# Forty record scatters of a graph network kernel, moved from its counting stage to later stages

### What is the reference?

```
edge_index = jnp.stack([src, dst])
h = jnp.maximum(_layernorm(x, axis=-1), 0.0)
x = x + _L0_gnn_ref(h, W1, b1, W2, b2, edge_index)             # out = segment_sum(h[s] * norm, d), twice
h = jnp.maximum(_layernorm(x, axis=-1), 0.0)
x = x + _L1_gnn_ref(h, edge_index, edge_attr_2, ...)
...
# _L1_gnn_ref
messages = h_fwd[src] * direction[:, 0:1] + h_rev[src] * direction[:, 1:2]
scores = leaky_relu(jnp.einsum('ef,hf->eh', messages, attn_forward[0]))
exp_scores = jnp.exp(scores - scores.max(axis=0, keepdims=True))
norm = exp_scores / (segment_sum(exp_scores, dst)[dst] + 1e-10)
out = [segment_sum(messages * norm[:, hd:hd + 1], dst) for hd in range(H)]
```

### What does the change do?

The counting stage issues no scatters of records. The calls of later stages ask for more: both normalisations 16 for 12, the projections without bias 18 for 16, the split 12 for 8, each of the two passes over the table 91 for 88. Those calls and the unchanged ones add up to 270 of 287 before the edge layer, whose call takes what is left.

```diff
@@ normalise: gpsimd
-                scatter_records(pool, records, 12)
+                scatter_records(pool, records, 16)
@@ project: gpsimd
-                scatter_records(pool, records, 4 if biased else 16)
+                scatter_records(pool, records, 4 if biased else 18)
@@ adjacency: gpsimd
             for n in range(PLAIN_TURNS * SLOTS, G):
                 group(n, n % SLOTS)
-                scatter_records(pool, records, 2)
                 landed(n)
@@ gcn_pass: gpsimd
-            scatter_records(pool, records, 88)
+            scatter_records(pool, records, 91)
@@ split_scaled: gpsimd
-            scatter_records(pool, records, 8)
+            scatter_records(pool, records, 12)
```

### What did one profiled run look like?

The page is one execution under the profiler, slowest core; times in us unless marked ns, Lnnn a source line. Parts: engine busy times, 40 slices in busy tenths (PEclk is TensorE's granted clock), DMA queues, the critical chain, the costliest instruction groups (busy, mean ns, idle before and its releaser), DMA issues. The chain is left out here.

```text
span 4139.4 us, 77150 instructions
## 1 busy us (share of the span) xinstructions
PE 2893.4 (70%) x28223; PEld 2498.7 (60%) x28223; DVE 3296.5 (80%) x5805; ACT 2707.9 (65%) x5587; POOL 1342.1 (32%) x1116
## 2 busy tenths in 40 slices
PE   1214444436882566554699996999969999769997
PEld 1113223224452344333699986999968999669997
DVE  4996777744434788876799996999969999699998
ACT  1226666651003555542699995999949999579997
POOL 1777888877665777760000000000000000000000
PEclk9997676668995666765799997999979999789999
DMA  8223232216632222231022211121111122102122
GB/s 303 28 28 37 28 37 29 17 9 146 166 92 57 53 54 54 54 48 37 11 66 62 61 36 46 48 79 45 56 43 46 50 69 64 41 14 80 47 64 64
DMA packets 327212, 245.31 MB, mean 59 GB/s; under 512 B 83400, under 2 KB 315082, under 8 KB 325834
## 3 DMA queue, kind: packets, MB, share of 16 engines
q1 hardware_dynamic: 243348, 187.18, 15.4%
q0 software_dynamic: 78944, 29.73, 7.5%
q10 hardware_dynamic: 4566, 23.91, 1.4%
HBM read 212.41 MB, written 28.32 MB: 58 GB/s over the span
## 5 line engine op out<-in xcount | busy, mean ns | idle before, releaser
L462 POOL DMA_INDIRECT table<-adj_value,adj_cell x392 | 625.7, 1596 | 218.2 <-issue 145.5
L762 DVE TENSOR_SCALAR_CACHE_REDUCE adj_same<-adj_rows,adj_key 128x1792 bf16<-128x1792 f32 (+1 forms) x392 | 457.8, 1209 | 140.4 <-PE adj_ps_c L535 80.2
L535 PE MATMUL adj_ps_c<-adj_pair,adj_same 128*128 128x2 bf16 x2940 | 130.6, 166 | 488.7 <-DVE adj_same L762 178.9
L1053 POOL DMA_INDIRECT l_row<-node_rows,l_rec x416 | 419.6, 1009 | 134.4 <-issue 126.5
L1599 PE MATMUL g3a_ps<-g_parts,g3a_pos 128*128 128x195 bf16 x2500 | 429.1, 249 | 40.1 <-DVE g3a_side L1705 38.9
L1599 PE MATMUL g1a_ps<-g_parts,g1a_pos 128*128 128x195 bf16 x2500 | 428.9, 249 | 37.6 <-DVE g1a_side L1705 36.2
L1599 PE MATMUL g2a_ps<-g_parts,g2a_pos 128*128 128x195 bf16 x2500 | 429.3, 249 | 36.2 <-DVE g2a_side L1705 34.6
L1599 PE MATMUL g0a_ps<-g_parts,g0a_pos 128*128 128x195 bf16 x2500 | 429.0, 249 | 34.6 <-DVE g0a_side L1705 33.1
L535 PEld LDWEIGHTS adj_ps_c<-adj_pair,adj_same 128*128 128x128 bf16 x2940 | 125.1, 103 | 542.0 <-issue 516.1
L1066 PE MATMUL l_ps<-l_value,l_hot 128*128 128x260 f32 x832 | 329.0, 554 | 162.4 <-DVE l_acc L1234 91.7
L1601 PE MATMUL g2a_ps<-g_parts,g2a_side 128*128 128x195 bf16 x2500 | 429.1, 248 | 0.0
(11 more groups left out here) (417 smaller groups left out, 7174.3 us busy)
## 6 DMA issues: line engine op xcount, KB each, us to landing
gcn_cols<-table SPq DMA_DIRECT2D x24, 1600.0 KB, 8.2
g_cols<-table SPq DMA_DIRECT2D x32, 1024.0 KB, 5.4
adj_rows<-key_rows SPq DMA_DIRECT2D x28, 896.0 KB
table<-zeros ACTq DMA_DIRECT2D x8, 2512.5 KB, 27.0
g_cols<-table SPq DMA_DIRECT2D x16, 1152.0 KB, 5.9
g_cols<-table SPq DMA_DIRECT2D x24, 768.0 KB, 4.7
g_er<-er_rows SPq DMA_DIRECT2D x64, 256.0 KB, 3.5
g_cols<-table SPq DMA_DIRECT2D x12, 864.0 KB, 5.1
```

Of the source, the lines that this page charges most:

```text
L462: pool.indirect_dma_start(out=table.rearrange("(w o) -> w o", o=1), out_offset=bass.IndirectOffsetOnAxis(cell[:, u, k:k + 1], 0), in_=valu ...
L535: last = pe.matmul(ps[u][:, 2 * k:2 * k + 2], same[:, r * GT + k, :], equal, start=(j == 0 and k == 0), stop=False, skip_group_check=True)
L762: dve.tensor_scalar(same[:, r * GT + j:(r + 1) * GT, :].rearrange("p k q -> p (k q)"), rows[:, u, j * P:GT * P], key[:, bass.ds(n * GT + j ...
L1053: pool.indirect_dma_start(out=row[:, u, k, :], out_offset=None, in_=node_rows, in_offset=bass.IndirectOffsetOnAxis(rec[:, j, 0:1].bitcast( ...
```

### How fast was the old version?

| | before |
|---|---|
| time, median of three | 4142.53 us |
| the profiled execution's own time, and its span | 4141.25 us, 4139.4 us |
| busy, share of the span: TensorE, VectorE, ScalarE, GpSimd | 70%, 80%, 65%, 32% |
| adds into the table on GpSimd (L462) | 392, 1596 ns each |
| scatters of records on GpSimd (L140) | 287, 971 ns each, about 0.3 us between two |
| gathers of the edge layer on GpSimd (L1053) | 416, 1009 ns each |
| busy in 640 to 760 us of the counting stage: VectorE, ScalarE, GpSimd | 85.59, 80.03, 99.26 us of 120 |

### What was predicted before the run?

A ring through VectorE, TensorE and ScalarE, about 29 us per group, was taken to bound the counting stage, with GpSimd following. Terms -2.5 + 13.5 + 23.5 = +34.5 us gave 4177 us, range 4163 to 4189.

### What happened to the run time?

The edit cost 0.78% of the run time.

The changed kernel took 4173.84 us (median of five runs, 4163.74 to 4179.7) against 4143.19 us for the kernel before (median of five runs, 4139.51 to 4147.77). The ratio is 1.0078 with a 95% interval of 1.0067 to 1.0089. By that ratio the kernel lost about 32 us (28 to 37), 0.78%. The profiled execution took 4173.84 us, with a span of 4172.0 us against 4139.4.

What follows compares the result with a forecast made beforehand.

Steps and rivals of the forecast that it cites:

- The sum: Whole kernel: -2.5 us in the counting stage, +13.5 in stages between, +23.5 at the edge layer, together +34.5 us.
- The ring of three engines: Counting stage: VectorE, TensorE and ScalarE pace each other, about 29 us per group of 14 columns; GpSimd follows.
- strong counter-case: Counting stage: GpSimd paces the ring, 20 groups get 2.5 us shorter, about 4127 us; faster was given 0.07.
- GpSimd ends its last group sooner, and then the store of the sorted records ends the stage.: Counting stage's end: without 2.5 us of scatters per group GpSimd finishes earlier, the store ends it; 2 to 4 us gained.
- The edge layer, 23.5 us forecast: Before the edge layer's first gather: 17 x 1.26 = 21.4 us of scatters and about 2 us of landing, counting fully.
- The stages between, 13.5 us forecast: Four more scatters in each normalisation and the split, two in the first projection: about 3 + 2.5 + 5 + 3 us.
- GpSimd idles 11.83 us at the end: Both graph passes: GpSimd has this idle time at the end, so three more scatters fit in each.

### Why was the prediction right, and where one step of it was wrong?

The kernel became slower, 4173.84 us against 4143.19, because scatters left a place where they were nearly free for places where they are not. The main cause has two parts of about the same size. First, 17 scatters came to stand at the head of the edge layer, ahead of the load that its gathers wait for: with them alone moved, the head of that layer took 20.55 us longer and the kernel 14.5 us. Second, 23 went to the stages between: with them alone moved, those stages took 17.9 us longer and the kernel 15.7 us. The place they left gave back almost nothing, because the engine has to wait there for its adds to land with the scatters or without them: with all 40 left out altogether the kernel gained only 5 us (1 to 9).

**The sum.** I forecast 34.5 us more and 4177 us; by the ratio of the runs it is 32 us (28 to 37), and 36.2 us by the traces up to the first gather. That it came so close is in part luck: the stages between cost 4.3 us more than their terms, the edge layer 3.1 us less, and over its 416 gathers, at 1.307 us from one to the next against 1.314, the changed kernel made up another 2 us that no term had.

**The ring of three engines sets the pace of the counting stage.** I had read from the waits that VectorE, TensorE and ScalarE pace each other and that GpSimd only follows: ScalarE waits for VectorE's cells, TensorE for ScalarE's weights. As far as GpSimd goes this was right. With each group's two scatters issued after the wait for its adds instead of ahead of it, GpSimd's groups were 30.88 us apart and the values of ScalarE still 29.01. So the strong counter-case, in which GpSimd paces the stage and the kernel gets faster, at 4127 us, did not come about. That the other three pace each other is read from the waits alone; no run made one of them slower or faster.

**"GpSimd ends its last group sooner, and then the store of the sorted records ends the stage."** This step failed. I took the two scatters, 2.5 us per group, for work that could be taken out of GpSimd's group. They stood between the group's last add and the wait for its adds to land, and that wait lasts nearly as long as they do. Without them GpSimd waits 44.9 us in 18 groups where it had waited 4.4. The gap between two groups shrank only from 2.95 to 2.50 us, and pauses inside the groups, whose cause is open, took that back. So its adds ended at 904.58 us, not earlier than the 903.88 of before. GpSimd still ended the stage: VectorE's first instruction of the next one came 5.35 us after GpSimd's last record (5.61 before), while the store had been issued 9.85 us ahead of it, at 900.08 us. The gain of 2.1 us in the changed kernel's trace comes from the last pair (2.56 us), less the 0.7 us by which the adds ended later. The size that I gave, 2 to 4 us, came out by luck. What the row told me, had I asked: the gaps of 0.3 us around the scatters say that GpSimd is not idle, but not that it could go on without them, for the wait that comes next is hidden under them. Moving the same pairs behind the wait cost 38.5 us, which shows what the order was worth. The Trainium skill (Perfetto Trace Analysis, DMA Instruction — SWDGE (GPSIMD)) says that a GpSimd DMA's record ends when its descriptors are written and not when the data has moved; the trace agrees, since the next add waited 2.48 us after the record of the last one had ended. The Trainium skill (DMA: Bandwidth & Descriptors, Anatomy of one DMA — SWDGE (gpsimd) path) gives a fixed cost of about 2 us for one DMA, most of it until the write is confirmed; the waits of 2.2 to 2.9 us here, counted from the end of the last add's record, are of that size.

**The edge layer, 23.5 us forecast.** The mechanism was right, since all records must land before they are loaded, and then every gather starts later; 20.4 us were measured. I had added 21.4 us of scatters and about 2 us of landing to an opening of 8 us. But before the change that opening was not the load: VectorE was clearing its accumulator for 5.47 us in it (1297.65 to 1303.1 us), with the load beside it:

```profile
1297.65 5.47 DVE L1142 MEMSET l_acc<- 128x6500 f32 x1 [10.35 <-issue]
```

After the change that clearing (1313.39 to 1318.9 us) runs under the scatters. From the end of the last scatter's record to the first gather it takes 6.8 us: 1.15 until the load of the records is issued, where I had put 2 us of landing, and 5.6 from there to the gather.

**The stages between, 13.5 us forecast.** They took 17.8. The two normalisations cost 4.9 and 4.7 us and not 3 each. I had taken about 2 us of room there, and there was next to none. In the first of them, before the change, ScalarE's last record ended at 929.6 us and GpSimd's at 927.8; yet the next stage's first scatter came 3 us after GpSimd's last (2.99 us), much as after the change (2.81), when ScalarE ended over 3 us ahead of GpSimd. That speaks for GpSimd as the engine that set the end of this stage, although its last record was not the latest, and each further scatter counts nearly in full, 4 x 1.26 = 5.0 us. In the second the distance was 3.22 us before and 2.81 after, which leaves 0.4 us of room. The split (+4.7) and the first projection (+2.6) came as forecast; the passes took their three with 1.3 and -0.2 us. I had said of both passes that GpSimd idles 11.83 us at the end; the row shows the end of the first alone.

### What carries over to other kernels?

Cheap work of an engine that stands just ahead of a wait for its own DMAs may be free; its price is what the engine's next group loses or gains, not its busy time. So before such work is moved, look at what comes next in program order and how long that would take bare (here a bare wait of 2.50 us in a gap that was 2.95 us long with the pair in it), and see at the new place whether the engine is the last of its stage or stands at the head of a chain. Where a gap looks full, find the waits that it covers: the rows show only the part that sticks out.

### What did the runs show that I had not expected?

- A full GpSimd and an idle one gave nearly the same group time: 28.98 us between groups with two scatters in the gap, and 29.01 without any. The gap itself became 0.45 us shorter, and six pauses of 1.8 to 2.6 us inside the groups of adds gave that back. The kernel with all 40 scatters left out has six pauses at the same adds. The kernels that still issue one or two scatters in most gaps have none over 0.9 us, and with one scatter in most gaps GpSimd's adds ended at 898.83 and 900.44 us, 5 and 3.4 us earlier than before. What the pauses are, the traces do not show.
- GpSimd's own group and that of the other three engines are nearly the same length, and GpSimd kept starting 5 to 7 us after the values over 18 groups, both before and after the change. In the kernel with the scatters left out that distance fell from 5.8 to 3.2 us, and with one scatter in most gaps to 1.0 us. With the same program up to there, the adds ended at 904.58 us in one kernel and at 901.32 in the other: a single add took 1.567 us on average in the one and 1.551 in the other, over 266 adds. Why it did isn't settled.
- With GpSimd out of the way the stage has another end close by: in the kernel with 23 scatters moved, the adds were done at 900.44 us and the store of the sorted records was issued at 900.91, and VectorE began the next stage at 908.34, 7.43 us after the store. Before the change the store was issued at 898.58 us and VectorE began the next stage at 912.05. With the same 7.43 us it would have begun at 906.0, so by this estimate the scatters could never give more than about 6 us there.
